# The place of the far sample on VectorE, constant matrices made later, and five fillers fewer behind the batch norm

**Profile.** The page is one execution under the profiler, slowest core; times in us unless marked ns, Lnnn a source line. Parts: engine busy times, 40 slices in busy tenths (PEclk is TensorE's granted clock), DMA queues, the critical chain, the costliest instruction groups (busy, mean ns, idle before and its releaser), DMA issues.

```text
span 105.7 us, 2153 instructions
## 1 busy us (share of the span) xinstructions
PE 85.9 (81%) x771; PEld 58.3 (55%) x771; DVE 82.0 (78%) x276; ACT 58.3 (55%) x120; POOL 20.2 (19%) x42
## 2 busy tenths in 40 slices
PE   6978999999999999999209994999999897982000
PEld 5776554645555554557006783976969785761000
DVE  6669589999999999999999938997699446443500
ACT  2244585989998996787935023582270653433500
POOL 7927990000000000500018850000000000000000
PEclk9999999999999999999965599999999999999555
DMA  3683716988597856979400500000000000000195
GB/s 83 161 314 92 186 49 141 259 193 254 182 198 197 193 148 138 234 250 271 122 3 0 152 6 0 3 0 0 0 0 0 0 6 0 0 6 0 39 252 155
DMA packets 6282, 11.34 MB, mean 107 GB/s; under 512 B 1248, under 2 KB 3328, under 8 KB 6272
## 3 DMA queue, kind: packets, MB, share of 16 engines
q1 hardware_dynamic: 5296, 9.29, 33.1%
q0 software_dynamic: 816, 1.63, 6.5%
q10 hardware_dynamic: 160, 0.30, 0.9%
HBM read 3.10 MB, written 5.14 MB: 78 GB/s over the span
## 4 chain that ended last, share of the span: by engine, by line
PE 39%; DVE 36%; issue 7%; POOL 6%; ACT 4%; DVEq 0%; POOLq 0%; ACTq 0%
PE ps L665 9%; DVE rows_at_x L930 6%; PE ps L786 6%; PE ps L757 5%; PE ps L638 4%; DVE rows_at_x L945 4%; PE ps L627 4%; PE ps L720 3%; DVE rows_at_x L939 3%; DVE rows_at_x L951 3%; DVE row_difference L925 3%; DVE largest_abs_offset L919 3%; PE ps L743 2%; POOL slot_map L415 2%; DVE neighbour_row L941 2%
## 5 line engine op out<-in xcount | busy, mean ns | idle before, releaser
L665 PE MATMUL ps<-gmap,w_off_taps 128*64 128x288 f32 (+1 forms) x384 | 38.3, 414 | 1.0 <-DVE w_off_taps L899 1.0
L665 PEld LDWEIGHTS ps<-gmap,w_off_taps 128*64 128x64 f32 (+1 forms) x384 | 20.1, 133 | 18.4 <-issue 6.1
L479 ACT COPY rows_at_x<-x_differences 128x864 f32<-128x864 f32 x8 | 7.3, 910 | 4.3 <-DVE x_differences L907 2.3
L930 DVE COPY_PREDICATED rows_at_x<-positive_offsets,x_differences 128x864 f32<-128x864 int32 x8 | 9.5, 1189 | 0.0
L472 ACT ACTIVATE gmap<-x_pairs,gn_shift,gn_rstd 64x576 f32<-64x576 f32 x8 | 7.0, 873 | 0.5 <-DVE gn_shift L889 0.4
L490 ACT ACTIVATE positive_offsets<-ps 128x576 f32<-128x576 f32 x8 | 5.2, 652 | 3.4 <-PE ps L665 3.2
L627 PE MATMUL ps<-ident 128*128 128x128 f32 x54 | 6.9, 279 | 0.0
L583 ACT COPY centered_t<-ps 96x384 f32<-96x384 f32 x8 | 3.6, 475 | 5.8 <-PE ps L743 5.8
L627 PEld LDWEIGHTS ps<-ident 128*128 128x128 f32 x54 | 6.4, 192 | 0.4 <-DVE ar_images_and_places_max L1039 0.3
L504 ACT ACTIVATE abs_offsets<-offsets 128x576 f32<-128x576 f32 x8 | 6.4, 797 | 0.4 <-DVE row_difference L934 0.2
L945 DVE TENSOR_TENSOR rows_at_x<-rows_at_x,offsets 128x576 f32<-128x576 f32 x8 | 6.6, 826 | 0.0
(11 more groups left out here) (192 smaller groups left out, 171.4 us busy)
## 6 DMA issues: line engine op xcount, KB each, us to landing
offset_scratch<-offsets SPq DMA_DIRECT2D x8, 288.0 KB, 3.5
hmap<-gmap SPq DMA_DIRECT2D x16, 98.0 KB, 2.5
gmap_scratch<-gmap SPq DMA_DIRECT2D x8, 196.0 KB, 3.2
gmap<-gmap SPq DMA_DIRECT2D x7, 189.0 KB, 3.0
x_pairs<-in_x_dram SPq DMA_DIRECT2D x4, 288.0 KB, 3.2
x_halves<-in_x_dram POOLq DMA_DIRECT2D x2, 576.0 KB, 7.4
out_dram<-result SPq DMA_DIRECT2D x2, 360.0 KB, 4.2
out_dram<-result SPq DMA_DIRECT2D x2, 216.0 KB, 3.0
```

What stands on the lines that cost most here:

```text
L479: nc.scalar.copy(rows3(hrow[:, par]), windows(dx[:, par, 0:HH, 0:W], 3, MC - 1)).then_inc(left_ok, 1)
L665: return mm(ps[out, 2 * par + chunk, 0:Q], wt[rows, slot, out], conv_window(gmap[rows, b], at, NP), start=start, stop=stop)
L930: v.copy_predicated(rows3(h), windows(rows(pos[:, par, 1, :]), 3, 0).bitcast(i32), right).then_inc(along, 1)
```

**Timings so far.**

| what | before |
|---|---|
| time, median of 3 runs | 109.53 us (108.4 to 109.85) |
| the profiled execution's own time | 108.12 us |
| its span in the profile | 105.7 us |
| mean granted TensorE clock | 0.931 |
| TensorE busy | 85.9 us (81%) |
| VectorE busy | 82.0 us (78%) |
| ScalarE busy | 58.3 us (55%) |
| GpSimd busy | 20.2 us (19%) |

**Reference program.**

```python
x = x + L0(gn(x))      # offsets by a 3x3 convolution, deformed bilinear sampling, batch norm, relu, 1x1 convolution
x = x + L1(gn(x))      # covariance 64x64 of each image, its root by 5 Newton-Schulz steps, attention per channel
# L0: sampled = bilinear(xp, offset + grid), clipped at the border
mean, var = mean(xd, axis=(0, 2, 3)), var(xd, axis=(0, 2, 3))
xr = relu((xd - mean) * rsqrt(var + eps) * gamma + beta)
out = einsum("bchw,oc->bohw", xr, w_pw)
```

**Change tried.** Three things are moved or cut. The seven small operations for the far sample's row and column leave GpSimd, where they stood behind the second gather, and stand on VectorE behind the first zeroing of far samples, ahead of the rest of image 7's sampling; GpSimd waits for them by a new semaphore and then adds the gathered offset and clips. The constant matrices were all made ahead of image 0; now the unscaled sums `halfm` and `quadm` are made before `gn1_scale(2, ...)`, and the rest (`id64`, `id15`, the scalings, `halfd`, `quadd`) between the maximum of the counts and the load of the flag. Behind the batch norm's matmul stand 5 filler matmuls in place of 10.

```diff
--- before.py
+++ after.py
@@ -240,6 +240,7 @@
         rows_ok = sem("gather_rows_ready")
         slot_map_in = sem("slot_map_in")
         slot_off_in = sem("slot_offset_in")
+        first_rc_ok = sem("first_slot_own_row_col_ready")
         slot_rc_ok = sem("first_slot_row_col_ready")
         tents_ok = sem("first_slot_tents_ready")
         bn_mv = sem("bn_moments_ready")
@@ -426,14 +427,7 @@
             pool.wait_ge(rows_ok, 2)
             gather_offset()
             g = nc.gpsimd
-            ch, at, q, row = (slp[:, j:j + 1] for j in range(4))
-            steps.then(g.tensor_scalar(ch, in_seven, chans, -float(Q) / C, ALU.max, ALU.mult))
-            steps.link(g.tensor_scalar(at, at_seven, at_first, None, ALU.max))
-            steps.link(g.tensor_scalar(q, ch, at, None, ALU.add))
-            steps.link(g.tensor_scalar(row, q, 1.0 / W, 0.5 / W - 0.5, ALU.mult, ALU.add))
-            steps.link(g.tensor_scalar(slrc[:, 0:1], row, MAGIC, MAGIC, ALU.add, ALU.subtract))
-            steps.link(g.tensor_scalar(slrc[:, 1:2], slrc[:, 0:1], -float(W), q, ALU.mult, ALU.add))
-            steps.link(g.tensor_tensor(slrc[:], slrc[:], rowcol0[:], ALU.add))
+            pool.wait_ge(first_rc_ok, 1)
             pool.wait_ge(slot_off_in, 16)
             steps.link(g.tensor_tensor(slrc[:], slrc[:], slo[:], ALU.add))
             g.tensor_scalar(slrc[:], slrc[:], 0.0, float(H + 1), ALU.max, ALU.min).then_inc(slot_rc_ok, 1)
@@ -712,7 +706,7 @@
             stay_busy(10, 7)
             pe.wait_ge(bn_mv, 1)
             mm(pstat[:, 32:34], halfm[:], mom[:], start=True, stop=True).then_inc(bn_ps, 1)
-            stay_busy(10, 7)
+            stay_busy(5, 7)
             start_x1(B - 2)
 
             def pointwise(b):
@@ -854,18 +848,19 @@
             dve.wait_ge(consts, 1)
             v.tensor_tensor(pairm[:].rearrange("p (g k) -> p g k", k=2), *over(ident, 2), ALU.add).then_inc(mats, 1)
 
-            def late_constants():
+            def sum_of_halves():
                 idh = ident[:].rearrange("p (h c) -> p h c", h=2)
                 h0, h1 = (idh[:, j:j + 1, :].broadcast_to([P, 2, C]) for j in range(2))
-                then(v.tensor_tensor(halfm[:].rearrange("p (h c) -> p h c", h=2), h0, h1, ALU.add))
+                link(v.tensor_tensor(halfm[:].rearrange("p (h c) -> p h c", h=2), h0, h1, ALU.add))
+                then(v.tensor_tensor(quadm[:].rearrange("p (g k) -> p g k", k=2), *over(halfm, 2), ALU.add))
+
+            def late_constants():
                 link(v.tensor_tensor(id64[:], ident[:, 0:C], ident[:, C:P], ALU.add))
-                link(v.tensor_tensor(quadm[:].rearrange("p (g k) -> p g k", k=2), *over(halfm, 2), ALU.add))
+                then(v.tensor_scalar(id15[:], id64[:], 1.5, None, ALU.mult))
                 then(v.tensor_scalar(halfm[:], halfm[:], 0.5, None, ALU.mult))
-                then(v.tensor_scalar(id15[:], id64[:], 1.5, None, ALU.mult))
                 link(v.tensor_scalar(quadm[:], quadm[:], 0.25, None, ALU.mult))
-                v.tensor_tensor(halfd[:], ident[:], halfm[:], ALU.subtract)
-                then(v.tensor_tensor(quadd[:], ident[:], quadm[:], ALU.subtract))
-
+                then(v.tensor_tensor(halfd[:], ident[:], halfm[:], ALU.subtract))
+                link(v.tensor_tensor(quadd[:], ident[:], quadm[:], ALU.subtract))
 
             def gn1_mean_var(t0, t1):
                 for t in range(t0, t1):
@@ -977,11 +972,19 @@
                 link(v.scalar_tensor_tensor(at_first, chans, float(Q) / C, place, ALU.mult, ALU.add))
                 v.scalar_tensor_tensor(gidx[:, 0:1], at_seven, at_first, f_row0[:], ALU.max, ALU.add).then_inc(rows_ok, 1)
                 zero_far(0, 0, STATS)
+                ch, at, q, row = (slp[:, j:j + 1] for j in range(4))
+                then(v.tensor_scalar(ch, in_seven, chans, -float(Q) / C, ALU.max, ALU.mult))
+                link(v.tensor_scalar(at, at_seven, at_first, None, ALU.max))
+                link(v.tensor_tensor(q, ch, at, ALU.add))
+                link(v.tensor_scalar(row, q, 1.0 / W, 0.5 / W - 0.5, ALU.mult, ALU.add))
+                link(v.tensor_scalar(slrc[:, 0:1], row, MAGIC, MAGIC, ALU.add, ALU.subtract))
+                link(v.scalar_tensor_tensor(slrc[:, 1:2], slrc[:, 0:1], -float(W), q, ALU.mult, ALU.add))
+                v.tensor_tensor(slrc[:], slrc[:], rowcol0[:], ALU.add).then_inc(first_rc_ok, 1)
 
             differences(0, 0)
+            sum_of_halves()
             gn1_scale(2, 1, T)
             differences(1, 1)
-            late_constants()
             image_step(0, 0, ahead=False, before=False)
             for b in range(1, B - 1):
                 image_step(b, b % 2)
@@ -1037,6 +1040,7 @@
 
             dve.wait_ge(counts_ps, 1)
             v.reduce_max(most[:], ps[0:1, 7, 0:P], AXX).then_inc(most_ok, 1)
+            late_constants()
             dve.wait_ge(most_ok, 1)
             more = v.value_load(most[0:1, :].bitcast(i32))
             with v.If(more > TWO_BITS):
```

**Forecast.** TensorE and ScalarE were to set the pace up to image 1, VectorE the far sample; +1.4 us there, -0.1 us behind the batch norm, less part of the early 0.25 us, gave about +1.25: 110.8 us, range 109.7 to 112.0.

**Effect.** The kernel now needs 0.82% more time.

The changed kernel took 108.98 us (median of 11 runs, 108.7 to 109.14). Measured side by side it is slower by 0.8%: ratio 1.0082, 95% interval 1.0062 to 1.0102.

What follows compares the result with a forecast made beforehand.

Steps and rivals of the forecast that it cites:

- The early slack: Ahead of image 0: the matrices' 1.5 us are slack, of which at most 0.25 us comes back.
- VectorE takes over from GpSimd at the far sample: At the far sample: VectorE, no longer GpSimd, bounds the stretch; the weights start 1.05 to 1.85 us later.
- Five fillers fewer behind the batch norm's matmul: Behind the batch norm: 1.2 us of TensorE freed, but VectorE's statistics run without a pause; gain about 0.1 us.
- The way to the other side: Early slack carries through VectorE's unbroken loop, worth some 1.4 us, and load and branch are short: 108.9 us.

**Why the direction was right and the time was outside the range.**

**Main cause of the measured outcome.** Two additions to VectorE each fit into its idle time at the far sample, but not both. Before, VectorE sat idle for 2.05 us between the maximum of the counts (which starts at 61.33 us) and the weights of the far sample (63.66), and of these 0.85 us are the load of the flag and its branch: 1.2 us were free. The seven operations that find the sample's place pushed the maximum to 62.37, 1.04 us later, and the constant matrices took 1.16 us more behind it: 2.2 us of work for 1.2 us of room. At the same time ScalarE's tents, which the weights also wait for, came a microsecond earlier, at 62.62. So VectorE, not the tents, now sets the weights, at 64.65 us: 0.99 us later. With the matrices alone put back ahead of image 0 the kernel took 107.93 us, ratio 0.9971 (0.9948 to 0.9995), and the weights started at 63.47, set by VectorE. With the place alone put back on GpSimd the ratio was 1.0016 (0.9976 to 1.0056), with the weights at 63.87, set by the tents. That kernel's times spread from 107.96 to 109.91 us, so that the matrices are shown to be free there by its trace more than by its time. Four more matrices in the same place put 1.31 us more between the maximum and the weights, one for one.

**The early slack was no gain: right.** The prediction said that the 1.5 us of matrices ahead of image 0 were slack, with at most 0.25 us to come back, because VectorE waits for ScalarE's absolute offsets of image 1. The trace shows VectorE 1.6 us earlier at image 0 (14.16 for 15.77 us), with a wait of 0.41 us ahead of it for ScalarE's positive offsets, and behind it waits of 0.85 us for a DMA and of 0.71 us for those absolute offsets; image 1 came only 0.15 us earlier (20.21 for 20.36).

**VectorE takes over from GpSimd at the far sample: right, the size too large.** The delay of the weights was put at 1.05 to 1.85 us, with 1.4 in the sum; it was 0.99, just below that. The maximum was forecast at 62.5 and stood at 62.37, the end of the matrices near 64.0 and stood at 63.80: 0.2 us of the excess. The other 0.2 us is the load and branch: 0.7 to 1.5 us were allowed, and it took 0.85 us, the same in every kernel whose weights it bounds. The load's 0.54 us and the branch's 0.08 us stood in the trace before, and only short issue times came on top, so nothing in the rows spoke for 1.5 us.

**Five fillers fewer behind the batch norm's matmul: right.** The gain was put at 0.1 us and is 0.13 us in the trace (5.98 us in place of 6.11 from the batch norm's matmul to group norm 2's), and with ten fillers put back the ratio was 1.0083 beside the changed kernel's 1.0082. VectorE's copies of the far sample and its statistics run without a pause there, and TensorE's free time turned into a wait of 0.67 us for the first relu.

**The step that failed and put the time outside the range: the level it started from.** The forecast of 110.8 us with 109.7 to 112.0 was a sum of +1.25 us on the three runs' median of 109.53 us. Those three spread from 108.4 to 109.85, and the profiled execution took 108.12. Over 11 runs the median was 108.4 us, and the ratio puts the level to compare with at 108.1. A sum of +1.25 us on that is 109.35, 0.4 us above what was measured; the other 1.4 us of the miss are the level. The span of 105.7 us, on which every row was read, belonged to the 108.12 us, and the sum should have been added to that: 109.4, where 108.98 came.

**The way to the other side: did not happen.** It put the kernel at 108.9 us, if the early slack carried through VectorE's unbroken loop and load and branch were short. The slack did not carry through: 0.15 us of it reached image 1, and the load and branch, though short, could not fit 2.2 us of work into 1.2 us of room. That 108.98 us was measured is no sign for this way: its figure, too, was counted from 109.53 us, and its own terms (+1.05, -0.1, -1.4) give 109.1 even on that level. That the two figures lie close is chance.

**What to carry to other kernels.**

Idle time in a trace is one budget: subtract from it what the sequencer does there (here 0.85 us of load and branch), and then add up all that a change puts in, since two moves that are each free can together cost a microsecond. Making the other branch of a wait end earlier gains only as much as the engine itself has room for: with the matrices put back ahead of image 0 the tents were written 1.5 us earlier than before (62.10 for 63.62), and the weights started 0.19 us earlier. Add a forecast difference to the time of the execution whose trace was read, and look at the spread of the runs before trusting their median.

**What the runs showed of the hardware that was not expected.**

The same idle time of TensorE did not always have the same effect on its clock. Ahead of the batch norm's matmul TensorE idled 1.58 us in the kernel before, 1.54 us in the changed kernel and 1.53 us with ten fillers put back, and in these three traces its clock stayed at 2.4 GHz. After 1.72 us of idle, in the traced execution with the place on GpSimd, it fell to 1.2 GHz for some 3 us. After 2.85 us, with four more matrices, it fell for about as long in one traced execution and stayed at 2.4 GHz in another of the same kernel. In all of them the engine had run 2.5 us of fillers before the idle time. Where the clock fell, the stretch from the batch norm's matmul to group norm 2's took 6.66 and 6.67 us; where it held with five fillers, 5.98 us, also behind 2.85 us of idle. So a delay of VectorE can cost about 0.7 us more than its own length, but the length of the idle time alone does not tell whether it will, and what decides it is not shown.

The Trainium skill, "TensorE: Matmul & The Clock Gate", section "What's actually happening", describes the clock as binary between 1.2 and 2.4 GHz, released by activity and taken back behind idle. The two levels agree with these rows, which show 0.50 and 1.00; a value between, as 0.82 in a stretch of half a microsecond, is one in which the clock changed. Of the three traced executions with the longest idle times, two show the clock taken back behind it and one does not. Whether a fallen clock also explains part of the spread of the kernel before was not tried.
